# GpSimd's masked-bias products of block 0's attention, taken from the last two units to the first four

## The chip, the cores and the metric

The kernel is one program on all 8 cores of one Trainium2 chip. Each core computes 4 of the 32 images and no core waits for another. The metric is the device time of the slowest core in microseconds.

## What is computed

The input x is 32 images of 32 channels by 32 x 32 pixels, in fp32. They pass through a patch layernorm, two Swin blocks, and a non-local block. A Swin block is windowed attention followed by an MLP, each with a residual; block 1 shifts the windows by 4 and masks the pairs of tokens that the shift brought together:

```
h = layernorm(x); if shift: h = roll(h, (-4, -4))
q, k, v = (windows of 8x8 tokens of h) @ qkv_w + qkv_b        # 8 heads of 4 channels
attn = softmax(q k^T * SCALE + bias[rpb] + mask (block 1 only))
x = x + (attn v) @ pw + pb ;  x = x + gelu(layernorm(x) @ f1w + f1b) @ f2w + f2b
```

`bias` depends on the head and on the offset of the two tokens. `mask` is 0 or -100, and there are four kinds of it by the window's place: none, on the right edge, on the lower edge, in the corner.

## The kernel before

Each core holds its 4 images as 128 rows (4 images x 32 channels) by 1024 tokens. Both attention blocks run as 8 units (`UNITS0`); a unit is 2 windows of all 4 images. Every engine has its own instruction stream, written out by hand, and the engines meet through semaphores alone. The kernel computes the attention scores twice: once to find each row's maximum ("maximum scores", `max_scores`, L502), and once with the maxima subtracted for the exponentials ("exponent scores", `exp_scores`, L512 to L523).

In iteration u of the loop over units, the engines do this:

- **TensorE** (`att_tensor`): exponent scores of unit u (L512, L517, L523; the first L523 reads the maxima of u); two maximum scores of unit u+1; queries and keys of u+2 (L487, L488); the third maximum score of u+1, which waits for the first reduction of that unit to empty its PSUM bank; denominators of u-1 (L541); values of u+1 (L479); the fourth maximum score; the weighted sums of u (L535), which wait for ScalarE's Ln of the denominators of u-1; the projection of u-2 (L551).
- **VectorE** (`att_vector`): the residual of u-3 (L755); `qx` of u+1 (L718), the queries spread over the heads, 128x1024; four reductions of u+1 (L734, `mneg`); a transpose (L740) and the product `mxx` of u+1 (L743). `qx` and `mxx` each read two operands in SBUF; the reductions read PSUM.
- **ScalarE** (`att_scalar`): exponentials of u (L646), queries and keys of u+2 (L625, L632), Ln and Exp of the denominators of u-1 (L668, L671), values of u+1 (L655), query copies of u+2 (L640), a copy of the sums of u (L663).
- **GpSimd** (`att_pool`, `unit`): `normalise` of u-2 (L826, `ots`), `stage` of u+3 (L806, `hs`), `spread` of u+2 (two products L817 into `kbx`, the keys spread over the heads), and then the hook `between(u)`.

The maximum scores of block 1 need biases with the mask inside. GpSimd forms them in `bias_masked` from the table `byq[:, 1]`: a plain cast (L942, kind PLAIN = 3) and three sums with a mask (L943, kinds RIGHT = 0, BELOW = 1, BOTH = 2), each 128x512, into `bmq`. SP copies them by DMA into the bias rows of `kbx` (`bias_rows`, L973) once block 0's maximum scores have read the old ones (`a_mx`). `p_mask` counts the masks that are done. Before the change the hook reads:

```
if u < UNITS0 - 2: return
...
for n, kind in enumerate(((PLAIN, RIGHT), (BELOW, BOTH))[u - (UNITS0 - 2)]):
    bias_masked(kind).then_inc(p_mask, 1)
```

Of the kernel before, what the change touches and what calls it, by code (L numbers as in the profile page):

```python
# [28 lines left out]
UNITS0 = (SIDE // WS) * (SIDE // (2 * WS))  # L29
# [120 lines left out]
def build(nc, x, consts, spans, weights, places, biases, out):  # L150
    ctx = ExitStack()
    with ctx:
# [3 lines left out]
        def sem(name):  # L156
            return ctx.enter_context(nc.semaphore(name))
# [39 lines left out]
        def fold(blk, c):  # L197
# [62 lines left out]
        s_wts, s_rest, s_bm, s_biask = (  # L260
            sem("s_wts"), sem("s_rest"), sem("s_bm"), [sem(f"s_biask{b}") for b in range(2)])
        p_set, p_mask, s_onehot, s_ind, s_gw, s_bq0, s_bk0 = [sem(n) for n in (
            "p_set", "p_mask", "s_onehot", "s_ind", "s_gw", "s_bq0", "s_bk0")]
# [596 lines left out]
        def pool_settle(pool, op):  # L860

            pool_steps[0] += 1
            op.then_inc(p_set, 1)
            pool.wait_ge(p_set, pool_steps[0])
# [52 lines left out]
        def attention_zeros(pool):  # L917

            pool_settle(pool, nc.gpsimd.memset(vx[:].rearrange("p b t h e -> p (b t h e)"), 0.0))
            for j in range(2):  # L920
                for e in range(2):
                    at = 16 + 8 * e + HD * j
                    op = nc.gpsimd.memset(vx[64 * j:64 * j + 64].rearrange("p b t (g e) c -> p (b t) g e c", e=2)
                                          [:, :, :, e, at:at + HD], 1.0)
            return op
# [13 lines left out]
        def bias_masked(kind):  # L939
            to, plain = bmq[:, kind], byq[:, 1].rearrange("p (h m) -> p h m", h=NH)  # L940
            if kind == 3:
                return nc.gpsimd.tensor_copy(to, plain)  # L942
            return nc.gpsimd.tensor_tensor(  # L943
                to, plain, mask[:, kind].unsqueeze(1).broadcast_to([P, NH, WTOK]), ALU.add)
# [21 lines left out]
        def bias_rows(sp, b, ws, kind):  # L966

            for a in range(2):
                other = slice(64 - 64 * a, 128 - 64 * a)
                to = kbx[other].rearrange("p b (w a) h m -> p b a w (h m)", a=2)[:, b, a, ws]  # L970
                biases_of = bmq[other, kind].rearrange("p h m -> p (h m)").unsqueeze(1)\
                    .broadcast_to([64, ws.stop - ws.start, NH * WTOK])
                sp.dma_start(to.bitcast(F32), biases_of.bitcast(F32)).then_inc(s_biask[b], 16)  # L973

        def value_weights(pool):

            pool_settle(pool, nc.gpsimd.tensor_tensor(wg1[:], v("wg"), const("gone"), ALU.add))
            pool_settle(pool, nc.gpsimd.tensor_copy(wghi[:], wg1[:]))
            pool_settle(pool, nc.gpsimd.tensor_tensor(wglo[:], wg1[:], wghi[:].bitcast(F32), ALU.subtract))
            gp = const("gpart")  # L980
            nc.gpsimd.tensor_scalar(wgt[:], wghi[:].bitcast(F32), gp[:, 0:1], 0.0, ALU.mult, ALU.add)
            pool_settle(pool, nc.gpsimd.tensor_scalar(wgu[:], wglo[:].bitcast(F32), gp[:, 1:2], 0.0, ALU.mult, ALU.add))
            nc.gpsimd.tensor_tensor(gw[:], wgt[:], wgu[:], ALU.add).then_inc(s_gw, 1)
# [259 lines left out]
        def nl_sync(sp):  # L1243
            def operands(i, at=slice(0, TOK)):

                r = slice(C * i, C * i + C)
                for dst, parts in ((lop, (hi4, lo4, hi4)), (rop, (hi4, hi4, lo4))):
                    for n, part in enumerate(parts):
                        sp.dma_start(dst[C * n:C * n + C, i, at].bitcast(F32), part[r, at].bitcast(F32)).then_inc(n_ops[i], 16)

            def shift_row(u):
                sp.wait_ge(n_cr, u + 1)
                h = u % 2
                sp.dma_start(rop[P - 1:P, u // 2, h * HALF:(h + 1) * HALF].bitcast(F32), cr[:, u % 2, :].bitcast(F32))\
                    .then_inc(n_c[u], 16)

            def beside(u):

                i = u // 2
                for q in range(QUAD):  # L1260
                    y = image_rows(u, q)
                    sp.dma_start(xq[C * q:C * q + C, u, :], xb[C * i:C * i + C, y * SIDE:y * SIDE + P]).then_inc(n_xq[u], 16)

            def store(u):
                sp.wait_ge(n_res, u + 1)
                for q in range(QUAD):
                    y = image_rows(u, q)
                    sp.dma_start(out[u // 2, :, y:y + ROWS, :], res[C * q:C * q + C, u % 2]).then_inc(n_out[u % 2], 16)


            sp.wait_ge(n_lo, 1)
            operands(0, slice(0, HALF))
            for i in range(IMGS - 1):
                beside(2 * i)
            sp.wait_ge(n_lo, 2)
            operands(1)
            shift_row(0)
            operands(2)
            shift_row(1)
            operands(3)  # L1280
            beside(2 * IMGS - 2)
            shift_row(2)
            for u in range(PARTS):
                if u + 3 < PARTS:
                    shift_row(u + 3)
                if u < IMGS:
                    beside(2 * u + 1)
                store(u)
# [2 lines left out]
        TOTAL = 2 * UNITS0  # L1291
        FIRST_CONSTS = spans["img4"][0]
        CONST_LOADED = 16
        RIGHT, BELOW, BOTH, PLAIN = range(4)
        FOLDED = 4

        @block.sync
        def _(sp):
            sp.dma_start(cst[:, 0:FIRST_CONSTS], consts[:, 0:FIRST_CONSTS]).then_inc(s_const, 16)
            sp.dma_start(wts[:], weights).then_inc(s_wts, 16)  # L1300
            sp.dma_start(cst[:, FIRST_CONSTS:], consts[:, FIRST_CONSTS:]).then_inc(s_rest, 16)
            for n in range(2):
                for r in range(2):
                    sp.dma_start(byk[64 * r:64 * r + 64, n], biases[n, 1]).then_inc(s_byk, 16)
            for r in range(2):
                sp.dma_start(byq[64 * r:64 * r + 64, 1], biases[1, 0]).then_inc(s_bm, 16)

            sp.wait_ge(p_mask, 2)
            sp.wait_ge(a_mx, 4 * UNITS0)
            bias_rows(sp, 0, slice(0, 2), PLAIN)  # L1310
            bias_rows(sp, 1, slice(0, 1), PLAIN)
            bias_rows(sp, 1, slice(1, 2), RIGHT)
            sp.wait_ge(p_mask, 4)
            sp.wait_ge(a_mx, 4 * (TOTAL - 3))
            bias_rows(sp, 0, slice(0, 2), BELOW)
            sp.wait_ge(a_mx, 4 * (TOTAL - 2))
            bias_rows(sp, 1, slice(0, 1), BELOW)
            bias_rows(sp, 1, slice(1, 2), BOTH)
            nl_sync(sp)
            for n in range(2):  # L1320
                sp.wait_ge(n_out[n], 16 * QUAD * PARTS // 2)

        @block.gpsimd
        def _(pool):
            pool_settle(pool, attention_zeros(pool))
            pool.wait_ge(s_const, CONST_LOADED)
            pool.wait_ge(s_wts, 16)
            pool.wait_ge(s_rest, 16)
            weights_pool(pool, 0)
            weights_pool(pool, 1)  # L1330

            def between(u):

                if u < UNITS0 - 2:
                    return
                pool.wait_ge(s_bm, 32)
                pool.wait_ge(a_kb, 2 * UNITS0)
                pool.wait_ge(a_hs, UNITS0)
                pool.wait_ge(a_ots, u - 1)
                for n, kind in enumerate(((PLAIN, RIGHT), (BELOW, BOTH))[u - (UNITS0 - 2)]):  # L1340
                    bias_masked(kind).then_inc(p_mask, 1)
                    pool.wait_ge(p_mask, 2 * (u - (UNITS0 - 2)) + n + 1)

            att_pool(pool, 0, UNITS0, xb, 1, between)

            pool.wait_ge(a_ots, UNITS0)
            value_weights(pool)
            pool.wait_ge(s_gw, 1)

            def rows_beside(u):  # L1350

                tile, i = ((lop, 1.0), (rop, 0.0))[u % 2], u // 2
                if i < IMGS:
                    pool.wait_ge(a_kb, 2 * min(UNITS0 + u + 3, 2 * UNITS0))
                    pool.wait_ge(a_hs, min(UNITS0 + u + 4, 2 * UNITS0))
                    pool.wait_ge(a_ots, UNITS0 + max(u - 1, 0))
                    nc.gpsimd.memset(tile[0][3 * C:P, i].bitcast(F32), tile[1]).then_inc(n_zero, 1)
                    pool.wait_ge(n_zero, u + 1)

            att_pool(pool, UNITS0, UNITS0, xa, 3, rows_beside)  # L1360
            nl_pool(pool)
# [201 lines left out]
```

## Time and profile before

| | us |
|---|---|
| median of 3 runs | 281.09 (280.43 to 282.21) |
| the profiled execution's own time | 281.62 |
| its span, slowest core (core 2) | 279.8 |
| spans of the 8 cores | 276.3 to 279.8 |
| TensorE busy | 243.8 (87%) |
| ScalarE busy | 177.4 (63%) |
| VectorE busy | 176.4 (63%) |
| GpSimd busy | 119.0 (43%) |

The span runs from the first to the last instruction of the slowest core; the execution's time also holds 1.8 us around it. Block 0's attention lies between about 23 and 98 us, block 1's between about 107 and 196 us; the rest behind it is the non-local block. Busy shares are over the whole span, which has stages with different limits.

### The profile page before, as it was taken

To read this page: it belongs to the slowest core of one execution; us is meant where nothing else is said; L and a number is where in the kernel's file an instruction comes from. 1 tells how busy PE (TensorE), PEld (TensorE's weight loads), DVE (VectorE), ACT (ScalarE), POOL (GpSimd) and SP (SyncE) were. 2 spreads that over 40 slices of the span, in tenths; PEclk is the share of its full clock that TensorE was granted. 3 is DMA by queue.
4 is the path that set the end of the run, shared out by engine and by line. 5 is a ranking of instruction groups with operands and counts; after the bars stand their busy time and mean duration, and the time that the engine had idled before them with its cause. 6 is when DMAs were issued, how large, how long until landed. Compare 5 with 4: busy or idle time off the path is not lost.

```text
span 279.8 us, 7179 instructions; the slowest of 8 cores (276.3 to 279.8 us)
## 1 busy us (share of the span) xinstructions
PE 243.8 (87%) x2782; PEld 159.4 (57%) x2782; DVE 176.4 (63%) x291; ACT 177.4 (63%) x429; POOL 119.0 (43%) x148
## 2 busy tenths in 40 slices
PE   1894999999989899776999999879799999999981
PEld 1463756666655658344666676556557555656430
DVE  2075959999992214727897987512369978888222
ACT  1496347878876737724787777474451677778780
POOL 3182948988884303505797979210000001111111
PEclk9999589999999999959999999999999999999997
DMA  6800000000006000000000330000215630100100
GB/s 177 257 6 0 2 1 4 1 2 2 2 4 152 2 2 0 0 0 2 1 2 2 80 77 4 2 2 0 56 27 116 158 79 7 23 18 21 22 11 19
DMA packets 6897, 9.43 MB, mean 34 GB/s; under 512 B 1840, under 2 KB 3920, under 8 KB 6864
## 3 DMA queue, kind: packets, MB, share of 16 engines
q1 hardware_dynamic: 6416, 8.20, 12.0%
q10 hardware_dynamic: 448, 0.79, 1.2%
q8 instruction: 22, 0.36, 0.5%
q14 instruction: 11, 0.09, 0.1%
HBM read 3.06 MB, written 0.52 MB: 13 GB/s over the span
## 4 chain that ended last, share of the span: by engine, by line
PE 43%; DVE 6%; issue 5%; ACT 2%; POOL 0%; DVEq 0%; POOLq 0%
PE ps L1029 12%; PE ps L1086 6%; PE ps L535 3%; PE ps L517 2%; PE ps L512 2%; PE ps L359 2%; PE ps L502 2%; PE ps L523 2%; DVE mneg L734 2%; PE ps L519 2%; PE ps L397 1%; PE ps L541 1%; PE ps L1100 1%; PE ps L408 1%; PE ps L1069 1%
## 5 line engine op out<-in xcount | busy, mean ns | idle before, releaser
L817 POOL TENSOR_TENSOR kbx<-k,cst 64x1024 fp32r<-64x1024 f32 x30 | 63.8, 2127 | 24.3 <-PE ps L502 12.3
L734 DVE TENSOR_REDUCE mneg<-ps 128x8 f32<-128x512 f32 x64 | 42.6, 688 | 13.6 <-PE ps L502 12.7
L646 ACT ACTIVATE ex<-ps 128x512 f32<-128x512 f32 x64 | 35.0, 602 | 23.0 <-PE ps L523 21.5
L1138 DVE TENSOR_REDUCE m<-ps 128x1 f32<-128x512 f32 x64 | 39.9, 676 | 10.0 <-PE ps L1029 9.9
L1029 PE MATMUL ps<-rop,lop 127*128 127x512 f32 (+1 forms) x128 | 41.5, 437 | 2.0 <-ACT ex L1213 0.9
L718 DVE TENSOR_TENSOR qx<-q,cst 128x1024 f32<-128x1024 f32 x16 | 38.6, 2413 | 0.0
L1213 ACT ACTIVATE ex<-ps 128x512 f32<-128x512 f32 x64 | 34.7, 604 | 5.6 <-PE ps L1029 5.5
L1227 POOL TENSOR_TENSOR tmp<-nd,rcp 128x128 f32<-128x128 f32 x7 | 3.2, 459 | 79.7 <-DVE rcp L1154 79.7
L359 PE MATMUL ps<-cst 128*128 128x128 f32 x168 | 26.5, 300 | 6.1 <-DMA cst<-shape_constants 6.1
L502 PE MATMUL ps<-kbx,qm 128*128 128x512 f32 x64 | 26.6, 460 | 4.1 <-DVE mneg L734 4.0
L1029 PEld LDWEIGHTS ps<-rop,lop 127*128 127x128 f32 (+1 forms) x128 | 22.0, 189 | 14.0 <-DVE m L1138 4.6
L359 PEld LDWEIGHTS ps<-cst 128*128 128x128 f32 x168 | 24.7, 211 | 8.9 <-DMA cst<-shape_constants 6.1
L517 PE MATMUL ps<-bst,keyhot 128*128 128x512 f32 x64 | 28.1, 440 | 0.0
L523 PE MATMUL ps<-mxx,ind 128*128 128x512 f32 x64 | 25.8, 404 | 0.0
L517 PEld LDWEIGHTS ps<-bst,keyhot 128*128 128x128 f32 x64 | 12.6, 197 | 16.9 <-issue 14.6
L512 PE MATMUL ps<-qx,k 32*64 32x512 f32 x256 | 19.6, 671 | 1.9 <-DVE qx L718 1.9
L640 ACT ACTIVATE qm<-q 32x128 fp32r<-32x128 f32 x64 | 19.6, 307 | 0.9
L826 POOL TENSOR_TENSOR ots<-nd,rden 128x256 f32<-128x256 f32 x14 | 14.6, 1044 | 13.0 <-ACT rden L671 12.2
L535 PE MATMUL ps<-ex,vx 128*32 128x64 f32 x1024 | 17.6, 220 | 2.4 <-ACT lden L668 1.1
L535 PEld LDWEIGHTS ps<-ex,vx 128*32 128x32 f32 x1024 | 15.4, 110 | 7.1 <-issue 5.2
L363 ACT ACTIVATE sq<-ps 128x512 f32<-128x512 f32 x10 | 5.8, 592 | 19.4 <-PE ps L338 19.4
L1086 PE MATMUL ps<-ex,gv 128*32 128x512 f32 x128 | 17.1, 604 | 0.8 <-ACT ex L1213 0.7
(123 smaller groups left out, 382.7 us busy)
## 6 DMA issues: line engine op xcount, KB each, us to landing
kbx<-bmq SPq DMA_DIRECT2D x4, 256.0 KB, 4.5
kbx<-bmq SPq DMA_DIRECT2D x8, 128.0 KB, 2.8
lop<-hi SPq DMA_DIRECT2D x6, 128.0 KB, 2.3
rop<-hi SPq DMA_DIRECT2D x6, 128.0 KB, 2.4
cst<-shape_constants SPq DMA_DIRECT2D x1, 752.0 KB, 11.0
xa<-x_dram ACTq DMA_DIRECT2D x2, 256.0 KB, 7.3
byk<-biases_dram SPq DMA_DIRECT2D x4, 128.0 KB, 9.9
xq<-xb SPq DMA_DIRECT2D x32, 16.0 KB, 1.8
```

The lines of the kernel that those rows point to most:

```text
L359: nc.tensor.matmul(ps[:, bank, 0:P], centre, centre, start=True, stop=True)
L502: nc.tensor.matmul(ps[:, 2 + at % 2, :], qm[:, b, t].rearrange("p j n -> p (j n)"), kbx[:, b, t].rearrange("p h m -> p (h m)"), start=True ...
L517: nc.tensor.matmul(o, keyhot[:], bst[:, blk], start=False, stop=False)
L535: mm = nc.tensor.matmul(po[32 * g:32 * g + 32, WTOK * i:WTOK * i + WTOK], vx[:, b, i, h, :], ex[:, b, i, WTOK * h:WTOK * h + WTOK], start= ...
L646: nc.scalar.activation(ex[:, b, i, :], ps[:, EXP_BANKS[i], :], ACT.Exp).then_inc(a_exp, 1)
L718: nc.vector.tensor_tensor(qx[:, b], q32[:, b].unsqueeze(2).broadcast_to([P, 2, NH, WTOK]), head8.unsqueeze(1).unsqueeze(3).broadcast_to([P ...
L734: nc.vector.tensor_reduce(mneg[:, b, NH * t:NH * t + NH], ps[:, 2 + at % 2, :].rearrange("p (h m) -> p h m", h=NH), AX_X, ALU.max, negate= ...
L817: nc.gpsimd.tensor_tensor(pairs(kbx, b, a)[r], k32[r, b].unsqueeze(2).broadcast_to([64, 2, NH, WTOK]), head8[r].unsqueeze(1).unsqueeze(3). ...
L1029: return nc.tensor.matmul(out, lhs[:, i, nb * P:(nb + 1) * P], rhs[:, i, h * HALF:(h + 1) * HALF], start=True, stop=True)
L1086: mm = nc.tensor.matmul(py[C * s:C * s + C, :], gv[:, u // 2 % 2, nb, :], e3[:, nb, :], start=(q == 0), stop=(q == 1))
L1138: nc.vector.tensor_reduce(m16[:, i % 2, nb, half:half + 1], ps[:, m % 3, :], AX_X, ALU.max).then_inc(n_red, 1)
L1213: nc.scalar.activation(e3[:, e % BLOCKS, :], ps[:, 3 + e % 3, :], ACT.Exp).then_inc(n_exp, 1)
```

## The change

GpSimd forms one of the four masked biases in each of units 0, 1, 2 and 3, in the order RIGHT, BELOW, BOTH, PLAIN, right behind the two spreads of that unit. It forms none in the last two units. SP waits once for all four, ahead of its first copies, where it waited for two ahead of the first and for four ahead of the third. The hook now has GpSimd wait in every unit until its own spreads are counted (`a_kb`). The waits on `a_hs` and `a_ots`, which the hook had in the last two units, are gone.

```diff
@@ sync
-            sp.wait_ge(p_mask, 2)
+            RIGHT, BELOW, BOTH, PLAIN = range(4)
+            sp.wait_ge(p_mask, 4)
             sp.wait_ge(a_mx, 4 * UNITS0)
             bias_rows(sp, 0, slice(0, 2), PLAIN)
             bias_rows(sp, 1, slice(0, 1), PLAIN)
             bias_rows(sp, 1, slice(1, 2), RIGHT)
-            sp.wait_ge(p_mask, 4)
             sp.wait_ge(a_mx, 4 * (TOTAL - 3))
@@ gpsimd
             def between(u):
 
-                if u < UNITS0 - 2:
-                    return
-                pool.wait_ge(s_bm, 32)
-                pool.wait_ge(a_kb, 2 * UNITS0)
-                pool.wait_ge(a_hs, UNITS0)
-                pool.wait_ge(a_ots, u - 1)
-                for n, kind in enumerate(((PLAIN, RIGHT), (BELOW, BOTH))[u - (UNITS0 - 2)]):
-                    bias_masked(kind).then_inc(p_mask, 1)
-                    pool.wait_ge(p_mask, 2 * (u - (UNITS0 - 2)) + n + 1)
+                if u == 0:
+                    pool.wait_ge(s_bm, 32)
+
+                pool.wait_ge(a_kb, 2 * min(u + 3, UNITS0))
+                if u < 4:
+                    bias_masked(u).then_inc(p_mask, 1)
+                    pool.wait_ge(p_mask, u + 1)
```

## Rows read from the trace of the kernel before

**Rows 1.** The page's first part: busy time and share of each engine.
```profile
PE 243.8 (87%) x2782; PEld 159.4 (57%) x2782; DVE 176.4 (63%) x291; ACT 177.4 (63%) x429; POOL 119.0 (43%) x148
```

**Rows 2.** Waits of TensorE, 40 to 96 us: total, times, longest.
```profile
PE ps L502 <- DVE mneg L734: 1.9, 7, 0.6
```

**Rows 3.** Timeline, 40 to 100 us: start, length, engine, line, operation, count, idle before.
```profile
49.21 1.11 PE L512 MATMUL ps<-qx,k 32*64 32x512 f32 x16
...
56.32 1.11 PE L512 MATMUL ps<-qx,k 32*64 32x512 f32 x16
...
63.36 1.11 PE L512 MATMUL ps<-qx,k 32*64 32x512 f32 x16
...
64.75 0.39 PE L523 MATMUL ps<-mxx,ind 128*128 128x512 f32 x1
...
66.79 2.03 DVE L734 TENSOR_REDUCE mneg<-ps 128x8 f32<-128x512 f32 x3 [0.30 <-PE ps L502]
...
67.63 0.47 PE L502 MATMUL ps<-kbx,qm 128*128 128x512 f32 x1 [0.19 <-DVE mneg L734]
...
68.56 0.38 ACT L668 ACTIVATE lden<-ps 128x256 f32<-128x256 f32 x1 [0.47 <-PE ps L541]
...
69.09 1.10 PE L535 MATMUL ps<-ex,vx 128*32 128x64 f32 x64
...
70.41 1.11 PE L512 MATMUL ps<-qx,k 32*64 32x512 f32 x16
```

**Rows 4.** Timeline of GpSimd (POOL) in the middle units of block 0.
```profile
47.15 4.39 POOL L817 TENSOR_TENSOR kbx<-k,cst 64x1024 fp32r<-64x1024 f32 x2 [0.91 <-ACT k L632]
...
54.03 4.29 POOL L817 TENSOR_TENSOR kbx<-k,cst 64x1024 fp32r<-64x1024 f32 x2 [0.47 <-PE ps L502]
...
61.13 4.28 POOL L817 TENSOR_TENSOR kbx<-k,cst 64x1024 fp32r<-64x1024 f32 x2 [0.78 <-PE ps L502]
65.49 1.59 POOL L826 TENSOR_TENSOR ots<-nd,rden 128x256 f32<-128x256 f32 x1
67.03 0.40 POOL L806 COPY hs<-xb 128x64 f32<-128x64 f32 x2
68.18 4.27 POOL L817 TENSOR_TENSOR kbx<-k,cst 64x1024 fp32r<-64x1024 f32 x2 [0.75 <-PE ps L502]
```

**Rows 5.** Timeline of VectorE's (DVE) two-operand products in block 0.
```profile
43.04 2.93 DVE L718 TENSOR_TENSOR qx<-q,cst 128x1024 f32<-128x1024 f32 x1
...
49.09 0.69 DVE L743 TENSOR_TENSOR mxx<-mrow,cst 128x512 fp32r<-128x512 f32 x1
49.69 2.93 DVE L718 TENSOR_TENSOR qx<-q,cst 128x1024 f32<-128x1024 f32 x1
...
62.95 0.69 DVE L743 TENSOR_TENSOR mxx<-mrow,cst 128x512 fp32r<-128x512 f32 x1
...
63.94 2.55 DVE L718 TENSOR_TENSOR qx<-q,cst 128x1024 f32<-128x1024 f32 x1
```

**Rows 6.** Timelines at 27 and 117 us: single spreads and products that meet.
```profile
27.05 2.88 POOL L817 TENSOR_TENSOR kbx<-k,cst 64x1024 fp32r<-64x1024 f32 x1 [3.70 <-ACT k L632]
...
28.20 2.82 DVE L718 TENSOR_TENSOR qx<-q,cst 128x1024 f32<-128x1024 f32 x1
...
117.01 1.90 POOL L817 TENSOR_TENSOR kbx<-k,cst 64x1024 fp32r<-64x1024 f32 x1
...
117.68 1.78 DVE L743 TENSOR_TENSOR mxx<-mrow,cst 128x512 fp32r<-128x512 f32 x1
```

**Rows 7.** Timeline of GpSimd and SP's queue at the end of block 0's units.
```profile
81.34 0.61 POOL L942 CAST bmq<-byq 128x512 fp32r<-128x512 f32 x1 [0.16 <-POOL ots L826]
...
82.03 1.28 POOL L943 TENSOR_TENSOR bmq<-byq,cst 128x512 fp32r<-128x512 f32 x1
...
83.33 4.93 SPq L973 DMA_DIRECT2D kbx<-bmq  x6
...
84.68 2.88 POOL L943 TENSOR_TENSOR bmq<-byq,cst 128x512 fp32r<-128x512 f32 x2 [0.17 <-POOL ots L826]
...
90.86 0.74 POOL L826 TENSOR_TENSOR ots<-nd,rden 128x256 f32<-128x256 f32 x1 [3.30 <-ACT rden L671]
```

More of the change, by code:

```diff
@@ L1293, in build @@
         CONST_LOADED = 16
-        RIGHT, BELOW, BOTH, PLAIN = range(4)
         FOLDED = 4
```

## The prediction

> **What bounds the kernel now.** I read the busy shares, then who waits for whom in block 0's attention, then one unit of it in order of time, and last GpSimd's and VectorE's own order. TensorE is busy 87% of the span and GpSimd 43% [rows 1], but that average says nothing of the units that receive the new work. In the loop over units TensorE starts a unit every 7.05 us: the first product of units 2, 3, 4 and 5 starts at 49.21, 56.32, 63.36 and 70.41 [rows 3]. Call these T2 to T5. Inside unit 4 TensorE issues the exponent scores, then the next unit's maximum scores, and its third of these (67.63) goes as soon as VectorE's first reduction (66.79, 0.69 long) has emptied the bank; the denominators, ScalarE's Ln (68.56) and the sums (69.09) follow from there, and T5 (70.41) follows the sums [rows 3]. TensorE's only large wait there is for that reduction: 1.9 us in 7 pieces, some 0.2 a unit [rows 2]. So the unit has one chain: scores, first reduction at T+3.43, third maximum score at T+4.27, Ln, sums, next T.
>
> GpSimd is nearly full in this loop too. A pair of key spreads takes 4.28, the normalising product 1.59, the staging 0.40, and the idle time ahead of the next pair is only 0.78 [rows 4]. VectorE is the third: its big product qx (L718) takes 2.55 to 2.93 in the loop, starting at 43.04 and 63.94 [rows 5], and ends at 66.49, 0.3 before the first reduction needs the engine.
>
> **How the two engines hold each other up.** A spread ran 27.05 to 29.93; qx, issued at 28.20, ended at 31.02, which is 1.09 behind it. Later a spread ran 117.01 to 118.91 and the maxima's product mxx (L743), issued at 117.68, ended at 119.46, 0.55 behind it, though it takes 0.69 elsewhere [rows 5, 6]. The waiting product starts when the other engine's instruction ends. So qx, issued at 63.94 under the second spread, ends 1.08 behind that spread's end at 65.41 [rows 4, 5], and normalise, queued behind it, is stretched from 0.74 to 1.59 and ends 0.6 behind qx [rows 4, 7]. Where one waits, price it by what remains after the release: qx 1.08, mxx 0.55, normalise 0.6, a second spread 1.76 (mxx released at 63.64, spread done at 65.41 [rows 4, 5]). A first spread alone is 1.90 [rows 6].
>
> **What is removed.** In the last two units the cast (0.61) and a product (1.28) run at 81.34 to 83.31, and two products in 2.88 from 84.68 [rows 7]. GpSimd then idles 3.30 before the normalise at 90.86, and the one before that waited for ScalarE [rows 7]. Removing these 4.8 us gives nothing. On SP's queue the first copies of biases start at 83.33, just as the second mask ends (83.31); with four masks done long before, they start when the last maximum score of unit 7 is done, at most 0.2 earlier. Their readers are in block 1's attention. SP's later wait for four masks becomes part of the first and holds nothing back. Value 0, bounds 0 and -0.2. The bias table these masks read is loaded at the start and needed now near 45 us instead of 81; I take that wait as 0, since SP issues it at the head of its queue.
>
> **What is added.** GpSimd gets one mask behind each of spread pairs 2 to 5, that is, ahead of normalise and staging, in units 0 to 3: three products and one cast. Alone a product costs 1.28 plus 0.08 to the next start; behind a release I take 1.15, the product less the 0.13 that the other waiting forms lose of their length. The added a_kb waits ask only for GpSimd's own spreads, for which normalise waits now. Queued behind each mask are normalise (for the projection), staging (for the keys two units on) and the next spreads (for the maximum scores). I follow them unit by unit:
> - Unit 0: qx releases at 45.97 [rows 5], the mask ends 47.12, staging (0.41 now that it is not blocked) 47.61, spread pair 3 starts 47.69 instead of 47.15 [rows 4]. Its first spread ends 49.59; mxx, issued 49.09 [rows 5], ends 50.14 instead of 49.78; the second spread ends 51.90, qx 52.98. The first reduction can start 0.06 before qx's listed end, 52.92 (such starts overlap: qx at 49.69, mxx listed to 49.78 [rows 5]); TensorE allows it at T2+3.43 = 52.65. **Loss 0.27**, T3 = 56.59.
> - Unit 1: mask ends 54.13 behind qx, normalise 54.94, staging 55.33, spread pair 4 starts 55.41 instead of 54.03 and its first ends 57.31. mxx comes at T3-0.41 and is held to 57.86 (its reader is at T+1.39 [rows 3], 57.98: just in time). Second spread 59.62, qx 60.70, reduction 60.64 against T3+3.43 = 60.02. **Loss 0.62**, T4 = 64.25.
> - Unit 2: mask 61.85, normalise 62.66 (the projection, just ahead of T4, wants it some 63.9), staging 63.05, pair 5 starts 63.13 instead of 61.13. First spread 65.03, mxx 65.58 (needed 65.64), second 67.34 (third maximum score needs it at T4+4.27 = 68.52), qx 68.42, reduction 68.36 against 67.68. **Loss 0.68**, T5 = 71.98.
> - Unit 3: the cast ends 68.90, normalise 69.71, staging 70.08, pair 6 starts 70.16. Second spread 74.37, qx 75.45, reduction 75.39 against 75.41. Loss 0. Pair 7 then waits for its keys again.
>
> The sum is 0.27 + 0.62 + 0.68 = 1.57 us. Between pairs 3, 4 and 5 the starts stand 7.7 apart, against TensorE's 7.05: with a mask GpSimd and its waits behind VectorE set the pace, and the slack of 0.78 a unit is used up in the first. None is given back: TensorE is full behind it. The profiled execution took 281.62 (span 279.8), so its like would take 283.2. The median of the runs shown is 281.09, 0.53 below it, so I predict 282.7, +0.6%. A measurement of this kernel tells about 1% from no change.
>
> The rows show the later product waiting out the earlier one whole [rows 5, 6]. The Trainium skill, SBUF — State Buffer, section Who interferes with whom, has a rule that speaks against this change: a VectorE instruction with two SBUF inputs and a GpSimd instruction that reads SBUF exclude each other for a whole instruction, in order of issue, while a reduction never contends. The masks leave a stretch in which VectorE reduces and enter one in which it multiplies; by the rule the sum is the 1.57 above, and by a rule of shared bandwidth, which these rows refute, the masks would also stretch qx.
>
> **The rivals.**
> - *Hidden, not slower.* qx ends early enough (before T+3.49) in each of units 1 to 3, and the lateness of GpSimd stays in its own slack. It would happen if VectorE's products got in between the two spreads, as qx did at 29.93 [rows 6]: then qx is done nearly 2 us sooner and only the second spread is late, and its reader at T+4.27 has 2.2 us to spare (T4+4.27 = 67.63 against 65.41). It decides at a first spread that is issued after mxx, at T-0.41 or later. Against it: in my working the first spread of pairs 3 to 6 is always already running when mxx comes, so the second one stands in the queue ahead of qx. Price 0: 281.1.
> - *Masks ahead of qx.* If a mask took its turn before the waiting qx, qx would end 1.28 later in units 1 and 2 and 0.6 in unit 3, and T with it: 1.57 + 3.2 = 4.8, so 285.9. Against it: of the five normalises of this stretch that come in the same place, the one shown [rows 4] stood behind qx. For it: a mask could come a little sooner than a normalise, having nothing but the spread ahead of it.
> - *Masks cost more, or mxx comes late for its reader.* Margins of 0.06 and 0.12 at the exponent scores are within what a semaphore takes. Some 0.3 more a unit, three times: 283.6.
> - *It does not do what it says.* The four masks move in any case; the only gain that could come is the 0.2 on SP's queue, which nobody waits for.
>
> **How the numbers follow.** The forecast with the late-mxx variant 0.70 (282.7, to 283.6), hidden or nearly so 0.20, masks ahead of qx 0.07, something that gains 0.03. The range of 8 in 10 takes in the hidden case at its middle and the late variant with a spread of 0.9 for the runs: 280.9 to 284.5. Faster by over 1% (under 278.3) 0.02; slower by over 1% (over 283.9) 0.14, from masks ahead of qx and the far end of the late variant; within 1% 0.84.
>
> **What the profile after would show.** Masks right behind spread pairs 2 to 5, each but the last ending some 1.15 behind qx; spread pairs 3, 4, 5 starting 0.5, 1.4 and 2.0 later than now; mxx held in units 1 to 4, to 1.0 to 1.8 us; T3, T4, T5 later by 0.3, 0.9 and 1.6, and no more after; the wait of TensorE's third maximum score grown by as much; normalise back to 0.73 where it follows a mask; in the last two units GpSimd idle and nothing earlier on TensorE. Wrong if TensorE's unit stays 7.05 throughout (hidden), if qx lasts over 3.5 us (masks ahead), or if the end moves by another amount than T6 does.

## The result, and the profile after

The changed kernel takes 284.38 us (median of 4 runs, 284.02 to 284.94) against 281.40 for the kernel before on the same chips: ratio 1.0109, 95% interval 1.0071 to 1.0147, so 2.0 to 4.1 us slower. I had forecast 282.7, a ratio of 1.006. The time lies inside my range (280.9 to 284.5) by only 0.1 us, the increase is nearly twice the forecast one, and my ratio is below the interval. I had given 0.14 to a time over 283.9, and that is where it came. The profiled execution took 284.46, with a span of 282.7 on its slowest core.

The waits of TensorE between 40 and 96 us, in the changed kernel (total, times, longest), answer to [rows 2]:

```profile
PE ps L502 <- DVE mneg L734: 3.5, 7, 0.8
```

Over the seven units, the third maximum score now waits 3.5 us for the first reduction, where it waited 1.9. Each unit in order of time, in the changed kernel, answers to [rows 3]: the starts of the units, the first reduction and the third maximum score of one of them, and exponent scores that wait for the maxima.

```profile
49.41 1.11 PE L512 MATMUL ps<-qx,k 32*64 32x512 f32 x16
...
56.84 1.11 PE L512 MATMUL ps<-qx,k 32*64 32x512 f32 x16
...
58.28 0.19 PEld L523 LDWEIGHTS ps<-mxx,ind 128*128 128x128 f32 x1 [0.21 <-DVE mxx L743]
...
61.01 2.03 DVE L734 TENSOR_REDUCE mneg<-ps 128x8 f32<-128x512 f32 x3
...
61.83 0.47 PE L502 MATMUL ps<-kbx,qm 128*128 128x512 f32 x1 [0.75 <-DVE mneg L734]
...
64.62 1.11 PE L512 MATMUL ps<-qx,k 32*64 32x512 f32 x16
...
72.45 1.11 PE L512 MATMUL ps<-qx,k 32*64 32x512 f32 x16
```

T2 to T5 are 49.41, 56.84, 64.62 and 72.45. The steps are 7.43, 7.78 and 7.83 where they were 7.11, 7.04 and 7.05. The reduction at 61.01 shows no idle time of VectorE ahead of it: the reduction waits for qx, no longer for TensorE (0.30 in [rows 3]). GpSimd of the changed kernel in those units answers to [rows 4] and [rows 7]:

```profile
47.95 4.23 POOL L817 TENSOR_TENSOR kbx<-k,cst 64x1024 fp32r<-64x1024 f32 x2 [0.17 <-POOL hs L806]
52.25 2.14 POOL L943 TENSOR_TENSOR bmq<-byq,cst 128x512 fp32r<-128x512 f32 x1
54.47 0.73 POOL L826 TENSOR_TENSOR ots<-nd,rden 128x256 f32<-128x256 f32 x1
55.14 0.41 POOL L806 COPY hs<-xb 128x64 f32<-128x64 f32 x2
55.78 4.22 POOL L817 TENSOR_TENSOR kbx<-k,cst 64x1024 fp32r<-64x1024 f32 x2 [0.23 <-POOL hs L806]
60.08 2.13 POOL L943 TENSOR_TENSOR bmq<-byq,cst 128x512 fp32r<-128x512 f32 x1
62.29 0.73 POOL L826 TENSOR_TENSOR ots<-nd,rden 128x256 f32<-128x256 f32 x1
62.97 0.41 POOL L806 COPY hs<-xb 128x64 f32<-128x64 f32 x2
63.61 4.22 POOL L817 TENSOR_TENSOR kbx<-k,cst 64x1024 fp32r<-64x1024 f32 x2 [0.23 <-POOL hs L806]
...
70.79 4.22 POOL L817 TENSOR_TENSOR kbx<-k,cst 64x1024 fp32r<-64x1024 f32 x2 [0.23 <-POOL hs L806]
...
85.95 0.74 POOL L826 TENSOR_TENSOR ots<-nd,rden 128x256 f32<-128x256 f32 x1 [2.60 <-ACT rden L671]
93.03 0.73 POOL L826 TENSOR_TENSOR ots<-nd,rden 128x256 f32<-128x256 f32 x1 [6.34 <-ACT rden L671]
```

GpSimd has no slack left in these units: what ends its idle time ahead of the spreads is its own staging, and it no longer waits for the keys or for TensorE. A mask that takes 1.28 alone takes 2.14, because it first waits for qx. The two last rows are the other end of the change: GpSimd idles 2.60 and 6.34 us ahead of the last two normalises, and no unit is shorter for it. The products of VectorE in the changed kernel answer to [rows 5]:

```profile
50.32 2.93 DVE L718 TENSOR_TENSOR qx<-q,cst 128x1024 f32<-128x1024 f32 x1
...
56.38 1.85 DVE L743 TENSOR_TENSOR mxx<-mrow,cst 128x512 fp32r<-128x512 f32 x1
...
58.54 2.55 DVE L718 TENSOR_TENSOR qx<-q,cst 128x1024 f32<-128x1024 f32 x1
...
64.20 1.86 DVE L743 TENSOR_TENSOR mxx<-mrow,cst 128x512 fp32r<-128x512 f32 x1
```

qx ends at 53.25, and the mask behind it at 54.39, 1.14 later.

**Three stretches.** From here on I split each core's time by marks: the first exponent score of unit 1 (T1) and of unit 7 (T7), GpSimd's first staging of block 1, its third one (which waits for the second half of the normalised image), and block 1's last normalise. All 8 cores agree on the first stretch within 0.06 us:

| profiled execution | T1 to T7 | block 1, first to third staging | from there to the last normalise |
|---|---|---|---|
| before | 43.24 to 43.30 | 20.0 (5 cores), 20.6 to 20.8 (3) | 57.5 |
| after | 45.21 to 45.24 | 20.9 to 21.4 (7 cores), 19.9 (1) | 57.5 (59.1 on that one) |

T7 to the first staging is 21.6 in both. So 1.96 us are lost in block 0's units, on every core. More is lost in block 1, whose program has not been touched: 0.9 to 1.4 us on the five cores that took 20.0 before, 0.8 us as the mean of the 8 cores, and 0.7 us on core 2, the slowest in both, which took 20.8 before already. The second loss goes with TensorE's granted clock, the clock that the profile shows the chip to have granted, as a share of full speed. Windows of core 0 of the kernel before, ahead of the first exponent scores of block 1, in them and behind them (length, busy of TensorE, granted clock):

```profile
115.51:119.51 4.00, 0.96 (x17) 1.00 0.00 0
119.51:123.51 4.00, 4.00 (x24) 0.57 0.00 0
123.51:127.51 4.00, 2.28 (x17) 1.00 0.00 0
```

The same windows of core 0 of the changed kernel, counted from its own first staging:

```profile
118.12:122.12 4.00, 0.96 (x17) 0.84 0.00 0
122.12:126.12 4.00, 4.00 (x22) 0.50 0.00 0
126.12:130.12 4.00, 2.87 (x14) 0.81 0.00 0
```

In both TensorE does 0.96 us of work in the first window, waiting for mxx and qx. Then the clock goes to the lower of its two levels (0.50), 1.2 GHz instead of 2.4. In the changed kernel it falls sooner and comes back later against the work, and it stays low about twice as long: what is missing to 1.00 adds up to 0.43 in the three windows before and to 0.16 + 0.50 + 0.19 = 0.85 after. On the one core of the changed kernel that took 19.9 and 59.1, core 2, the clock falls twice, some 10 us apart, and 0.42 is missing each time:

```profile
119.36:123.36 4.00, 0.95 (x17) 0.91 0.00 0
123.36:127.36 4.00, 4.00 (x24) 0.67 0.00 0
127.36:131.36 4.00, 2.28 (x16) 1.00 0.00 0
131.36:135.36 4.00, 3.47 (x76) 0.69 0.02 4
135.36:139.36 4.00, 4.00 (x29) 0.89 0.00 0
```

So on each of the changed kernel's 8 cores that much clock is missing twice over, in one long stretch or in two short ones. In the kernel before this holds for the three cores at 20.6 to 20.8; on the five at 20.0 it is missing once.

### The profile page after: what moved, and what is told of

The parts are those of the page before. It is cut to its first block, busy times and chain, and to the rows that moved or that the text cites. A ratio compares the mean times of both kernels' runs of the same rounds, so it can differ in the third digit from the quotient of the medians.

```text
span 282.7 us, 7180 instructions; the slowest of 8 cores (278.5 to 282.7 us)
## 1 busy us (share of the span) xinstructions
PE 244.2 (86%) x2782; PEld 158.9 (56%) x2782; DVE 179.6 (64%) x291; ACT 177.3 (63%) x429; POOL 118.5 (42%) x148
## 4 chain that ended last, share of the span: by engine, by line
PE 43%; DVE 6%; issue 5%; ACT 2%; POOL 0%; DVEq 0%; POOLq 0%
PE ps L1029 12%; PE ps L1086 6%; PE ps L535 3%; PE ps L512 3%; PE ps L517 2%; PE ps L359 2%; PE ps L502 2%; PE ps L523 2%; DVE mneg L734 2%; PE ps L519 2%; PE ps L397 1%; PE ps L541 1%; PE ps L1100 1%; PE ps L408 1%; PE ps L1069 1%
## 5 line engine op out<-in xcount | busy, mean ns | idle before, releaser
L359 PE MATMUL ps<-cst 128*128 128x128 f32 x168 | 25.6, 293 | 7.4 <-DMA cst<-shape_constants 7.4
L359 PEld LDWEIGHTS ps<-cst 128*128 128x128 f32 x168 | 23.8, 204 | 10.2 <-DMA cst<-shape_constants 7.4
L517 PE MATMUL ps<-bst,keyhot 128*128 128x512 f32 x64 | 27.2, 426 | 0.0
L535 PE MATMUL ps<-ex,vx 128*32 128x64 f32 x1024 | 18.4, 226 | 2.4 <-ACT lden L668 1.1
L535 PEld LDWEIGHTS ps<-ex,vx 128*32 128x32 f32 x1024 | 16.1, 113 | 7.1 <-issue 5.2
L826 POOL TENSOR_TENSOR ots<-nd,rden 128x256 f32<-128x256 f32 x14 | 11.9, 851 | 18.3 <-ACT rden L671 17.4
L502 PEld LDWEIGHTS ps<-kbx,qm 128*128 128x128 f32 x64 | 12.2, 194 | 11.2 <-issue 9.3
L363 ACT ACTIVATE sq<-ps 128x512 f32<-128x512 f32 x10 | 5.8, 593 | 20.1 <-PE ps L338 20.1
```

The costliest lines, as they stand in the source:

```text
L359: nc.tensor.matmul(ps[:, bank, 0:P], centre, centre, start=True, stop=True)
L502: nc.tensor.matmul(ps[:, 2 + at % 2, :], qm[:, b, t].rearrange("p j n -> p (j n)"), kbx[:, b, t].rearrange("p h m -> p (h m)"), start=True ...
L517: nc.tensor.matmul(o, keyhot[:], bst[:, blk], start=False, stop=False)
L535: mm = nc.tensor.matmul(po[32 * g:32 * g + 32, WTOK * i:WTOK * i + WTOK], vx[:, b, i, h, :], ex[:, b, i, WTOK * h:WTOK * h + WTOK], start= ...
```

## The experiments

Twelve kernels ran, in three groups of four. The kernel before ran beside each group: 281.43, 281.66 and 281.67. T1 to T7 and the staging times are read from one profiled execution of each kernel, on all 8 cores. `keep_clock(bank, n)` issues n matmuls of 128x128 whose result is not read; `...` stands for lines of an edit that are left out.

**Masks in both places.** The changed kernel, with the late masks put back as well.

```diff
+                if u >= UNITS0 - 2:
...
+                    for n, kind in enumerate(((3, 0), (1, 2))[u - (UNITS0 - 2)]):
+                        bias_masked(kind).then_inc(p_mask, 1)
...
```

> The masks are formed early, one in each of units 0 to 3, and a second time in the last two units, where the kernel before forms them. Units 1 to 7 (from the second unit's first exponent score to the eighth's) take 43.28 us before the change and 45.24 after it, on every core. Theory (the loss is all in the added work: qx ends late behind a late spread, and removing the late masks is worth nothing): 45.2 again, and a total equal to that of the changed kernel, 284.4, within 0.5. Rival (part of the loss comes from taking the masks out of the last units, or their DMA's earlier start): the units or the total fall back towards the kernel before by at least 0.5 us.

Measured: T1 to T7 45.23 to 45.24, total 284.25 (median of four runs, one of them 286.58), ratio 1.0133 (1.0088 to 1.0177). The theory holds: the loss in the units comes with the added masks, and their removal from the last units is worth nothing.

**Masks behind the loop.** None in any unit, all four behind the seventh normalise.

```diff
-                if u < 4:
-                    bias_masked(u).then_inc(p_mask, 1)
...
+            pool.wait_ge(a_ots, UNITS0 - 1)
+            for n, kind in enumerate((3, 0, 1, 2)):
+                bias_masked(kind).then_inc(p_mask, 1)
...
             pool.wait_ge(a_ots, UNITS0)
```

> All four masks are formed behind the last unit's normalise of block 0, at some 92 to 97 us, where GpSimd idles; none in any unit. Theory: units 1 to 7 take 43.28 as before (within 0.05), and the total is that of the kernel before (281.4, within 0.7). The biases' copies by DMA start some 10 us later and are still not waited for. Rival (the late place was itself worth or cost something): units 1 to 7 differ from 43.28 by over 0.2. A second thing to read: the 1.0 us that the changed kernel loses behind the units, on most cores, between block 1's first staging and its third (20.0 before on five cores, 21.0 after on seven), where TensorE's granted clock falls to 0.50. If it follows from the shift by 2 us it is not there in this kernel on most cores; if it follows from masks being absent from the last units, it is.

Measured: T1 to T7 43.26 to 43.32; first to third staging 20.0 on seven cores and 20.9 on one; total 281.23, ratio 1.0012 (0.9989 to 1.0035). Taking the masks out of the last units changes nothing in either stretch. It is the adding that costs.

**Every other unit.** One mask in each of units 0, 2, 4 and 6.

```diff
-                if u < 4:
-                    bias_masked(u).then_inc(p_mask, 1)
+                if u % 2 == 0:
+                    bias_masked(u // 2).then_inc(p_mask, 1)
...
```

> One mask in each of units 0, 2, 4 and 6 instead of 0 to 3. Theory (GpSimd's slack of about 0.7 us a unit takes up part of a mask if the unit behind has none): about 0.3 us is lost for each of units 0, 2 and 4 and nothing for unit 6, so units 1 to 7 take 44.2 (43.9 to 44.5), and the total is 282.3 plus up to 1 us if TensorE's clock falls early in block 1. Rival (each mask costs the same wherever it is, 1.96 / 4 or 1.96 / 3): 44.8 to 45.2.

Measured: T1 to T7 43.94 to 43.97, total 282.04, ratio 1.0035 (1.0016 to 1.0053). The steps from T1 on are 6.88, 7.43, 7.05, 7.42 and 7.08, and 8.11 into unit 7, against 6.87, 7.08, 7.05, 7.04, 7.10 and 8.10 on the same core before. The masks of units 0 and 2 cost 0.35 to 0.38 each, one step later, as their products come late; the units between are whole again; the mask of unit 4 would have to cost the step into unit 7, which shows nothing (that step is a microsecond longer than the others in the kernel before too; whether this hides the mask was not tested). At 44.2 I had counted one too many, but a mask does not cost the same wherever it is. GpSimd of this kernel on core 0 shows the recovery:

```profile
52.75 4.42 POOL L817 TENSOR_TENSOR kbx<-k,cst 64x1024 fp32r<-64x1024 f32 x2 [0.23 <-POOL hs L806]
57.25 2.16 POOL L943 TENSOR_TENSOR bmq<-byq,cst 128x512 fp32r<-128x512 f32 x1
...
60.80 4.22 POOL L817 TENSOR_TENSOR kbx<-k,cst 64x1024 fp32r<-64x1024 f32 x2 [0.23 <-PE ps L502]
...
67.27 4.41 POOL L817 TENSOR_TENSOR kbx<-k,cst 64x1024 fp32r<-64x1024 f32 x2 [0.23 <-POOL hs L806]
```

The pairs are 8.05 apart across a mask and 6.47 apart without one.

**Writing instead of adding.** In the four early places GpSimd writes zeros and reads nothing; the kernel leaves the masked biases out.

```diff
-                    bias_masked(u).then_inc(p_mask, 1)
+                    nc.gpsimd.memset(bmq[:, 0:3]..., 0.0).then_inc(p_mask, 1)
```

> In the four early places GpSimd writes zeros (a memset of 128x1536, about 1.4 us, longer than a mask's 1.28) instead of forming a mask; the masked biases used for block 1's maxima are left out (zeros). A memset reads nothing from SBUF. Theory (a mask is dear because it has to wait until VectorE's qx has ended, about 1 us, and then runs in front of normalise): the memset runs beside qx and ends at about the time qx does, so normalise, staging and the next spreads come at most 0.3 late and units 1 to 7 take 43.3 to 43.9. Rival (what counts is the length of work put into GpSimd's queue, whoever holds the port): 45.2 or more, as with the masks.

Measured: T1 to T7 43.26 to 43.31, total 281.45, ratio 1.0002 (0.9980 to 1.0025). This is the experiment that parts waiting from working. GpSimd and VectorE of this kernel:

```profile
57.36 2.54 DVE L718 TENSOR_TENSOR qx<-q,cst 128x1024 f32<-128x1024 f32 x1
58.88 1.39 POOL L1340 MEMSET bmq<- 128x1536 f32 x1
60.35 0.73 POOL L826 TENSOR_TENSOR ots<-nd,rden 128x256 f32<-128x256 f32 x1
61.02 0.41 POOL L806 COPY hs<-xb 128x64 f32<-128x64 f32 x2
61.66 4.22 POOL L817 TENSOR_TENSOR kbx<-k,cst 64x1024 fp32r<-64x1024 f32 x2 [0.23 <-POOL hs L806]
```

The memset (1.39) is longer than a mask alone (1.28), and it runs from 58.88 to 60.27 while qx runs to 59.90; the mask of the changed kernel took 2.14 in the same place. The spreads come at intervals of 7.06 (54.60, 61.66), and no unit is longer. An instruction that reads nothing costs nothing here, but only just: GpSimd's own cycle with a memset in it is 7.06, against TensorE's 7.05, and its idle time ahead of the spreads is the 0.23 behind its staging. It is the waiting for qx, on top of its length, that makes a mask too long for the slack.

**Half masks in all eight units.**

```diff
-                if u < 4:
-                    bias_masked(u).then_inc(p_mask, 1)
+                half_masked(u // 2, u % 2).then_inc(p_mask, 1)     # 4 of the 8 heads
```

> Each mask is formed in two halves of 4 heads (128x256), one half behind the spreads of each of the 8 units. Theory (GpSimd has some 0.7 us of slack a unit, and only what goes beyond it is lost): half a product takes about 0.7 instead of 1.28, so spread pairs start at most 0.1 to 0.3 late each unit, without piling up; units 1 to 7 take 43.3 to 43.9 and the total is 281.4 to 282. Rival (any work that waits for qx and stands ahead of normalise costs its unit 0.3 or more): 44.5 or more.

Measured: T1 to T7 43.83 to 43.85, total 281.67, ratio 0.9998 (0.9977 to 1.0019). The steps are 6.88, 7.09, 7.14, 7.29 and 7.33 (core 7): the halves cost nothing at first and then pile up, at 7.29 GpSimd's own cycle with a half in it. So they do not quite fit the slack; the 0.56 lost is too little for the totals to show.

**A later start of block 1, without masks.** The kernel before with matmuls whose result is not read, at the end of block 0, first 17 and then 8.

```diff
-            keep_clock(5, 6)
+            keep_clock(5, 6 + (17 if blk == 0 else 0))     # and with 8
```

> The kernel before, with 17 matmuls of 128x128 (2.0 us at the higher clock) added on TensorE at the end of block 0, behind the units, so that block 1 starts 2 us later while block 0's units and masks stay as they are. Units 1 to 7: 43.28. Theory (the changed kernel's further 1 us comes from block 1 starting 2 us later against whatever decides when the clock falls): first to third staging 21.0 on most cores instead of 20.04, total 3.0 above the kernel before. Rival (it comes from something else that the change does): 20.04 on most cores as before, total 2.0 above.

> As the run before it with fewer matmuls: 8 matmuls of 128x128 at the end of block 0 (17 had moved block 1's start by 3.8 us, 0.223 each, so 8 move it by 1.8, close to the 1.96 of the masks). Units 1 to 7: 43.28. Theory (a later start of block 1 by 2 us by itself moves TensorE's clock fall ahead of the stretch of exponent scores): first to third staging of block 1 near 21.0 on most cores, total 2.8 over the kernel before. Rival (it takes the masks, or the way in which the 2 us are spent): 20.04 on most cores, total 1.8 over.

Measured: the first moved block 1's start by 3.8 us, not 2.0, as a matmul took 0.223, twice what I had read. Its cores all show 20.0 to 20.1 (one of them with 59.1 behind it), and the total rose by those 3.8 (285.45, ratio 1.0143, 1.0106 to 1.0181). The second moved the start by 1.8: six cores show 21.0 to 21.3 and two show 19.9 with 59.2 behind it, as in the changed kernel, and the total is 284.66, ratio 1.0109 (1.0077 to 1.0140), 3.0 above and not 1.8. Windows of core 1 of the second kernel, as above:

```profile
117.35:121.35 4.00, 0.95 (x17) 0.87 0.00 0
121.35:125.35 4.00, 4.00 (x22) 0.50 0.00 0
125.35:129.35 4.00, 2.99 (x14) 0.77 0.00 0
```

So 1.8 us of matmuls ahead of block 1, with the masks where they were, costs a further microsecond as the 1.96 us of the masks does, while 3.8 us does not. The masks as such have no part in it. The granted clock of all runs bears this out, not of the profiled ones alone: its mean over all cores is 0.972 in the four runs each of the changed kernel, of the masks in both places and of the shift by 1.8, and 0.979 in the four of the shift by 3.8 and in the ten of the masks behind the loop. The kernel before has 0.977 to 0.979.

**Filling the gap.** 10 matmuls ahead of block 1's first exponent scores, in the kernel before and in the changed one; then 4 ahead of the variances and 8 ahead of the scores, in the kernel before.

```diff
                 pe.wait_ge(s_mres[1], 1)
+                keep_clock(7, 10)     # in the third kernel 8, and keep_clock(7, 4) ahead of variances(pe, 3, 1)
             for u in range(u0, end):
```

> The kernel before, with 10 matmuls of 128x128 added on TensorE (their result is not read) in the gap of block 1's first unit, where TensorE waits 1.86 us for mxx and qx and did 0.96 us of work in 4 us, ahead of the stretch with a granted clock of 0.50 to 0.57. Theory (TensorE's clock falls after that near-idle stretch): the granted clock stays at 1.00 there on most cores, the time from block 1's first staging to its third falls from 20.04 (five cores) or 20.8 (three cores) to about 19.5 on all, and the total falls by 0.5 to 1.2 us against the kernel before. Rival (the clock falls whatever TensorE does there, or the added matmuls come in the way): 20.0 to 21.0 as before, or up to 1 us more, and no gain.

> The changed kernel with the same 10 matmuls in block 1's gap. Units 1 to 7 take 45.24 as in the changed kernel. Theory (about 1 us of what the change costs is the clock in block 1's first unit): first to third staging 19.5 instead of 21.0, the total 283.0 to 283.6 instead of 284.4, that is, 1.6 to 2.2 above the kernel before. Rival (that 1 us has another cause): 21.0 and 284.4.

> The kernel before with matmuls in both gaps of block 1's first unit: 4 ahead of the variances (gap of 1.17 us) and 8 ahead of the exponent scores (gap of 1.86 us). With 10 in the second gap alone five cores took 18.98 from first to third staging and three 20.57, where the clock had fallen to 0.67 to 0.72 four microseconds sooner. Theory (a near-idle stretch is what the clock falls behind, and both gaps make it up): all eight cores at 18.98 with a clock of 1.00, total 280.2 to 281.0 against 281.6. Rival (the fall is only put off, and comes in the units behind, where two cores took 58.8 instead of 57.5): total within 0.4 of the kernel before.

Measured: with 10 in the kernel before, five cores took 19.0 (two of them with 58.8 to 58.9 behind it) and three 20.6; total 281.43, ratio 1.0012 (0.9984 to 1.0040). In the changed kernel all eight took 19.0, but five of them had 59.2 to 59.3 behind it; total 283.92, ratio 1.0067 (1.0042 to 1.0091). With both gaps filled all eight took 18.5, and all eight had 58.8 to 59.1 behind it; total 281.50, ratio 1.0012 (0.9985 to 1.0038). Where both gaps are filled the clock no longer falls at the exponent scores, but some microseconds on. With 10 matmuls in the one gap, three cores of the kernel before and three of the changed one show 19.0 and no later loss. Windows of core 0 of the kernel with both gaps filled:

```profile
123.00:127.00 4.00, 2.76 (x36) 0.72 0.00 0
127.00:131.00 4.00, 4.00 (x72) 0.85 0.00 0
```

My theory that filling the gap saves the microsecond falls for the kernel before: its total did not move, and where both gaps were filled the fall was put off on every core, as the rival there had it. For the changed kernel the ratio went from 1.0109 to 1.0067, less than I had said, with intervals that overlap.

**qx ahead of the second spread in block 1.** The kernel before, with one wait; then with 4 and 3 matmuls in the gaps as well.

```diff
                     r = slice(64 * a, 64 * a + 64)
+                    if blk == 1 and u == u0 + 1 and a == 1:
+                        pool.wait_ge(a_qx, u0 + 1)
```

> The kernel before with one wait: in block 1, the second spread of the second unit waits until VectorE's first qx is done, so that mxx (held 1.1 us behind that spread, 1.78 instead of 0.69) and qx do not wait for GpSimd. Theory (one engine's two-operand product waits out the other's whole instruction, and TensorE's first exponent scores wait for qx): mxx 0.69, the first exponent score 1.1 us earlier, the second spread ends near 16 us behind the first staging, which is ahead of its reader, first to third staging 18.9 on cores where it was 20.04, total 280.3 to 280.9 against 281.6. Rival (the second spread then is late for its reader, or the time is given back behind): no gain.

> Both: the second spread of block 1 waits for the first qx, and matmuls fill the two gaps (4 ahead of the variances, 3 ahead of the exponent scores). Theory: the clock stays at 1.00 and the exponent scores start 1.1 us earlier, so first to third staging takes 17.9 to 18.2 on all cores and the total is 279.4 to 280.2. Rival (the clock falls elsewhere in block 1): the units behind take over a microsecond more on several cores and the total is 280.5 or more.

Measured: qx first alone 280.92, ratio 0.9973 (0.9952 to 0.9995); six cores took 17.4 (three of them with 59.1 to 59.2 behind it) and two 20.2 to 20.3. With the matmuls 280.00, ratio 0.9933 (0.9910 to 0.9956), 1.9 us faster than the kernel before, and all eight took 17.4; three had 59.0 to 59.2 behind it. Products of core 0 of the second kernel, which answer to [rows 6]:

```profile
117.56 0.69 DVE L744 TENSOR_TENSOR mxx<-mrow,cst 128x512 fp32r<-128x512 f32 x1
118.17 1.22 DVE L719 TENSOR_TENSOR qx<-q,cst 128x1024 f32<-128x1024 f32 x1
119.46 1.91 POOL L820 TENSOR_TENSOR kbx<-k,cst 64x1024 fp32r<-64x1024 f32 x1 [2.65 <-DVE qx L719]
119.66 1.11 PE L512 MATMUL ps<-qx,k 32*64 32x512 f32 x16
```

mxx takes 0.69 where it took 1.78. Both expectations on the scores' start hold; the gain to the third staging is 2.6 instead of 1.1, as the clock stays up as well (windows of the same core):

```profile
117.09:121.09 4.00, 3.72 (x41) 1.00 0.00 0
121.09:125.09 4.00, 3.10 (x18) 1.00 0.01 4
```

The stage became shorter than I had expected (17.4, where I had 18.9 and 17.9 to 18.2), but three cores of each kernel lost part of it again later. These two are faster than both kernels of the case, the first only just.

## Why the prediction was right, and where it was not

- **What bounds the units.** Right. The chain through the first reduction, the third maximum score and the next T moved as described; its wait grew from 1.9 to 3.5 us. With the 0.21 and 0.26 that TensorE now waits for mxx, that is about the 1.96 us lost.
- **How the two engines hold each other up.** Right: the mask ended 1.14 behind qx (I took 1.15), mxx was held to 1.85 and 1.86 in the two middle units (1.68 and 1.74), and the write-only kernel shows that without reading there is no wait. That is the Trainium skill's rule (SBUF — State Buffer, Who interferes with whom) that a product with two SBUF inputs contends with what GpSimd reads and not with what it only writes; the trace agrees, with T1 to T7 at 43.26 to 43.31 us with the memsets against 45.24 with the masks.
- **What is removed: 0.** Right, shown from both sides (both places, behind the loop). The copies on SP's queue start at 85.37, with T7 2.15 later than before, so 0.1 earlier against the work, and nobody waits for them.
- **What is added: 1.57.** The mechanism was right, the size too small: the steps on core 2 lost 0.32, 0.74, 0.78 and 0.12, together 1.96, where I had 0.27, 0.62, 0.68 and 0. The term that was mis-sized is the hand-over from staging to the next spread: I took 0.08, and it is 0.23 (0.17 behind the first mask), a wait of GpSimd for its own signal that had been covered by the wait for the keys. Spread pairs stand 7.83 apart, not 7.72. Behind a mask the pairs started 0.07, 0.18, 0.29 and 0.44 later than I had worked out, counted from T1, and that accounts for nearly all of the 0.39.
- **The sum goes to the end as it stands.** Wrong, and the larger miss. I carried the loss of block 0 to the end one for one. 0.8 us more came in block 1 as the mean of the 8 cores, with TensorE's granted clock low for about twice as long on most of them, and I had looked at that clock in no row. That a shift of 1.8 us alone brings it is shown by the second shifted kernel. I had only written that another amount at the end than at T6 would count against me, and so it did.
- **The rivals.** Hidden: no. Masks ahead of qx: no, all four stood behind it. Late mxx: it came late for the exponent scores of two units, by 0.21 and 0.26, but the trace gives it no share in the loss: in the same units TensorE waited for the first reduction again, 0.75 in the one shown, and without the late mxx it would have waited the longer there. The size I gave this rival (0.9 in all, to 283.6) was not reached in the units. That the time still lies in the range, whose upper end rests on this rival and on the spread of the runs, is luck: the clock in block 1 filled the room.
- **Left open.** Why 1.8 or 1.96 us of shift costs the microsecond on 23 of 24 cores (19 of them by the third staging, 4 behind it), and 3.8 us on 1 of 8, is not explained. In the five kernels whose block 1 starts within 0.7 us of where it did, 30 of 40 cores are at 20.1 or below without a later loss. What decides the moment at which the clock falls was not found.

## What to carry to other kernels

An engine that is idle for 10% of a loop may have no room for an instruction that must first wait for another engine's to end: price it by what it waits for and by what stands behind it, and count the waits on the engine's own signals, which come into sight when the slack is gone. The memset, which reads nothing, just fitted in the same place. After a loss in one stage, look at the granted clock of the stages behind it before carrying the sum to the end, and look for the place where a product holds up the engine that TensorE waits for; reordering one such pair in block 1, with seven matmuls to fill the gaps, took 1.9 us off the kernel before.

## What the runs showed of the hardware that I had not expected

TensorE's clock fell, on every core, in each kernel that left block 1's gap whole. Where it stayed low for twice as long, or fell twice, the core took 0.5 to 1.6 us more for block 1's attention. Keeping TensorE busy in both gaps put the fall off: 18.5 instead of 20.0 to the third staging, but 58.8 to 59.1 instead of 57.5 behind it. Shortening the stretch itself as well (17.4 on all cores, with 57.5 behind it on five of eight) gave a gain that stayed in the total. And GpSimd's memset of 128x1536 ran at 1.39 us beside VectorE's qx, which ended 1.08 behind the spread that held it, as without a memset, while a sum of a third of that size took 2.14.
